# A macaron transformer block in fp32: c's rows turned by VectorE block transposes, and new orders over pairs of units

### Which function is being tuned?

```python
x = x + 0.5 * _L0_ffn_ref(_layernorm(x, axis=-1), ...)
x = x + _L0_attn_ref(_layernorm(x, axis=-1), Wq, Wk, Wv, Wo)
x = x + 0.5 * _L0_ffn_ref(_layernorm(x, axis=-1), ...)
# attention, for each block of 64 keys in order:
s = jnp.einsum('bhnqd,bhkd->bhnqk', qb, kj) * scale
m_new = jnp.maximum(m, s.max(axis=-1))
p = jnp.exp(s - m_new[..., None])
alpha = jnp.exp(m - m_new)
l_new = alpha * l + p.sum(axis=-1)
o_new = (alpha[..., None] * o + jnp.einsum('bhnqk,bhkd->bhnqd', p, vj)) / l_new[..., None]
```

### Which lines change?

The rows of c are turned by VectorE in place of TensorE: `ctile` holds 32 columns for each of its four tiles of queries, and four block transposes of 32 x 32 elements, each over 32 partitions and four tiles, write them into a spare part of `oT`, from which ScalarE copies them into `q_lc`. GpSimd adds two levels of each block's sum (64 to 32, and 32 to 16 values), so that VectorE's reduction reads half as much. The lists of TensorE, ScalarE, VectorE, GpSimd and the copies' queue are written out for a pair of units in place of a unit. Ahead of the first layer, the loads of its weights wait for the second batch of x, the loads of the attention's weights come after those, the router's weights are rounded without waiting for the others, VectorE's clearing of `rt` comes first, and the turning of x and the router's matmuls alternate by batch. The diff's core (the old lists stand in the kernel above):

```diff
+        ctT = [oT[HD + n * SUB:HD + (n + 1) * SUB, (B * PAIRS - 1) * S:B * PAIRS * S]
+               for n in range(2)]
...
-        ctile = sb("ctile", [P, QT, CR])
+        ctile = sb("ctile", [P, QT, SUB])
...
+            sp.wait_ge(w1_in_s, 16 * 2)
+            sp.wait_ge(w2_in_s, 16 * 2)
...
+            def pair_of_units(i, s):
+                p = pair(i, s + NU)
+                if s == 0 and is_turn(i) and is_turn(i + 1):
+                    load_xs((i + 1) // (H // NU))
+                if is_pair(p):
+                    sp.wait_ge(q_lo_s, p + 1)
+                    past(sp, sT_ps, QT * (unit(i, s) + 1))
+                    q_copies(s, 0, qk0_s)
+                    sp.wait_ge(k_lo_s, p + 1)
+                    k_copies(s, 0, qk0_s)
                 if s == 0 and is_turn(i):
                     past(sp, o_ps, pair(i, s))
                     v_copy(1)
...
+                if is_pair(p):
+                    past(sp, sT_ps, QT * (unit(i, s) + 2))
+                    q_copies(s + 1, 1, qk1_s)
+                    k_copies(s + 1, 1, qk1_s)
...
+                def halves(k, g):
+                    n = unit(i, s + k)
                     if is_unit(n):
                         pool.wait_ge(e_s, 2 * n + g + 1)
                         past(pool, bsum_s, 2 * n + g - 1)
                         ev = e_sb[:, g, :].rearrange("p (j k) -> p j k", k=BLK)
-                        pool.tensor_tensor(half[:, g, :, :], ev[:, :, 0:BLK // 2],
-                                           ev[:, :, BLK // 2:BLK], ALU.add).then_inc(half_s, 1)
-                    if g == 0 and job:
-                        split_lo(*job)
+                        hv = half[:, g, :, :]
+                        pool.tensor_tensor(hv, ev[:, :, 0:BLK // 2], ev[:, :, BLK // 2:BLK], ALU.add)\
+                            .then_inc(tree_s, 1)
+                        pool.wait_ge(tree_s, 2 * n + g + 1)
+                        pool.tensor_tensor(hv[:, :, 0:BLK // 4], hv[:, :, 0:BLK // 4],
+                                           hv[:, :, BLK // 4:BLK // 2], ALU.add).then_inc(half_s, 1)
+                job = v_split(i + 1) if s == 0 and is_turn(i + 1) else None
+                if job:
+                    split_hi(*job)
+                halves(2, 0)
+                if job:
+                    split_lo(*job)
+                job = qk_split(pair(i, s + 6)) if is_pair(pair(i, s + 6)) else None
+                if job:
+                    split_hi(*job)
+                halves(2, 1)
+                if job:
+                    split_lo(*job)
+                halves(3, 0)
+                halves(3, 1)
...
+            act.wait_ge(x_in_s[1], 16)
             act.dma_start(w_raw[:, 0:E * F].rearrange("d (e f) -> d e f", f=F),
...
-            act.wait_ge(w_in_s, 16 * 4)
             act.wait_ge(r_in_s, 32)
             nc.scalar.activation(router_hi[:, :], router_raw, ACT.Copy).then_inc(split_s, 1)
+            act.wait_ge(w1_in_s, 16 * 2)
...
                     if is_unit(u):
                         act.wait_ge(sT_ps, QT * u + k + 1)
-                        nc.scalar.activation(pTs[s % 2][:, k, :], psB[k % 2][:, :], ACT.Exp)\
+                        if u_k == 0 and k == QT // 2:
...
-                def c_rows():
+                def c_rows(k):
+                    m = unit(i, s + k)
                     if is_unit(m):
-                        act.wait_ge(cT_ps, m + 1)
-                        nc.scalar.activation(q_lc[(s + 1) % NU][HD:CR, :], psA[HD:CR, 0, :],
-                                             ACT.Copy).then_inc(cT_s, 1)
...
+                weighted(0, 0)
+                weighted(0, 1)
+                exps(2, 0)
+                logs(1)
+                q_hi()
+                exps(2, 1)
+                last_output()
+                weighted(0, 2)
+                weighted(0, 3)
+                c_rows(1)
+                k_hi()
+                weighted(1, 0)
+                weighted(1, 1)
+                exps(3, 0)
+                logs(2)
+                weighted(1, 2)
+                weighted(1, 3)
+                exps(3, 1)
+                c_rows(2)
+                v_part()
...
+            def first_normed():
+                for b in range(B):
+                    normed(0, b)
+                    if b >= 1:
+                        lo(0, b - 1)
+                lo(0, B - 1)
...
+                        past(dve, ln_in, m)
+                        V.tensor_reduce(bsum[:, g * 2 * NBLK:(g + 1) * 2 * NBLK],
+                                        half[:, g, :, 0:BLK // 4], AX.X, ALU.add).then_inc(bsum_s, 1)
...
-                    if is_unit(n):
-                        negated(g, maxima(g))
+                    step(V.tensor_tensor(ctile[:, :, 1 + NBLK:1 + 2 * NBLK].bitcast(fp32r), tiles(c),
+                                         ctile[:, :, 1:1 + NBLK], ALU.subtract))
+                def rows(k):
+                    m = unit(i, s + k)
+                    if is_unit(m):
+                        past(dve, cT_s, m - 1)
+                        to = ctT[k % 2].rearrange("r (t a i) -> r a t i", t=QT, i=SUB)
+                        for a in range(P // SUB):
+                            ins = V.transpose(to[:, a], ctile[a * SUB:(a + 1) * SUB, :, :])
+                        ins.then_inc(c_s, 1)
...
+                sums(1, 0)
+                prefix_maxima(1)
+                maxima(2, 0)
+                sums(1, 1)
+                differences(1)
+                running_sums(1)
+                maxima(2, 1)
+                weights(1)
+                q_lo()
+                prefix_maxima(2)
+                rows(1)
+                maxima(3, 0)
+                k_lo()
+                sums(2, 0)
+                sums(2, 1)
+                differences(2)
+                running_sums(2)
+                maxima(3, 1)
+                weights(2)
+                rows(2)
...
-                    turn_x(0, range(B))
-                    pe.wait_ge(router_s, 1)
+                    turn_x(0, range(1))
                 for b in range(B):
+                    if phase == 0:
+                        turn_x(0, range(b + 1, min(b + 2, B)))
...
-                    if g == 0:
-                        past(pe, cT_s, u + 1)
...
+                def first_products():
+                    if is_pair(pair(i, s)):
+                        pe.wait_ge(v_moved[s // 2], 16 * (i + 1))
+                        past(pe, o_s, pair(i, s))
+                        for k in range(QT // 2):
+                            pe.wait_ge(pT_s, QT * unit(i, s + 1) + k + 1)
+                            product(s // 2, k)
...
-                def turn_c():
-                    if not is_unit(m):
-                        return
-                    pe.wait_ge(c_s, m + 1)
-                    if is_unit(n):
-                        pe.wait_ge(e_s, 2 * n + 1)
-                    for q in range(QT):
-                        ins = T.transpose(psA[0:CR, 0, q * P:(q + 1) * P], ctile[:, q, :], ident[:, :])
-                    ins.then_inc(cT_ps, 1)
...
+                scoresT(0, 0)
+                scores(2, 0)
+                scoresT(0, 1)
+                add_c(0, 0)
+                add_c(0, 1)
+                scores(2, 1)
+                project_q()
+                scoresT(0, 2)
+                scoresT(0, 3)
+                last_products()
+                add_c(0, 2)
+                add_c(0, 3)
+                scores(3, 0)
+                project_k()
+                scoresT(1, 0)
+                scoresT(1, 1)
+                add_c(1, 0)
+                add_c(1, 1)
+                scores(3, 1)
+                scoresT(1, 2)
+                project_v()
+                scoresT(1, 3)
+                add_c(1, 2)
+                add_c(1, 3)
+                first_products()
```

More of the change, by code:

```diff
@@ L177, in macaron_kernel, with in_pairs @@
         TURNS = UNITS // NU
-        def in_slots(eng, slot, after={}):
+        def in_pairs(eng, pair_of_units, after=None):
             for i in (-1, 0):
[L181 to L184, removed]
+                for s in range(0, NU, 2):
+                    pair_of_units(i, s)
+                    if i < 0 and s == 0 and after:
+                        after()
             with eng.Fori(1, TURNS - 1) as i:
[L186 to L189, removed]
+                for s in range(0, NU, 2):
+                    pair_of_units(i, s)
+            for s in range(0, NU, 2):
+                pair_of_units(TURNS - 1, s)
         def unit(i, k):
@@ L423, in output, with pair_of_units, exps @@
                 nc.scalar.activation(oT[:, ds(p * S, S)], psY[:, :], ACT.Copy).then_inc(o_s, 1)
-            def slot(i, s):
-                u, m, n = unit(i, s), unit(i, s + 1), unit(i, s + 2)
-                def exps(g):
+            def pair_of_units(i, s):
+                def exps(k, g):
+                    n = unit(i, s + k)
                     if is_unit(n):
@@ L435, in exps, with weighted, q_hi @@
```

(142 more changed lines are left out.)

160 lines of the change are left out of this document (40 added, 120 removed).

### What does the profiler show before the change?

How to read it: one execution, slowest core, us unless ns; L and a number is a source line. 1 busy time by engine, 2 the same in 40 slices (tenths; PEclk the granted TensorE clock), 3 DMA queues, 4 the chain that set the end, 5 groups by cost and what they waited for, 6 DMA issues and landing times.

```text
span 756.0 us, 12852 instructions
## 1 busy us (share of the span) xinstructions
PE 683.9 (90%) x3176; PEld 432.7 (57%) x3176; DVE 521.6 (69%) x1511; ACT 468.7 (62%) x872; POOL 227.4 (30%) x254
## 2 busy tenths in 40 slices
PE   1599946899999999999999999999999998996997
PEld 1499934555555555555555555555555554445996
DVE  4677776767766767776776776776776674276776
ACT  1333324777777788777788778778777776123332
POOL 4200003344434344344333434334444432000000
PEclk9899969999999999999999999999999999997999
DMA  7000017354655445465453646445464540000000
GB/s 233 0 1 2 0 33 187 87 140 98 167 118 146 117 105 145 111 163 120 127 139 83 163 114 160 105 125 139 97 166 116 148 111 0 1 0 1 16 14 28
DMA packets 60307, 72.28 MB, mean 96 GB/s; under 512 B 7680, under 2 KB 31488, under 8 KB 60288
## 3 DMA queue, kind: packets, MB, share of 16 engines
q1 hardware_dynamic: 57632, 70.81, 37.2%
q10 hardware_dynamic: 2656, 1.25, 0.6%
HBM read 4.40 MB, written 1.05 MB: 7 GB/s over the span
## 4 chain that ended last, share of the span: by engine, by line
PE 63%; ACT 9%; issue 5%; DVE 3%; SPq 1%; POOL 1%; ACTq 1%; DMA 0%; POOLq 0%; DVEq 0%
PE psY L925 15%; PE psB L967 6%; PE psA L944 6%; PE psB L958 6%; PE psA L949 5%; ACT e_sb L434 5%; PE psA L1024 5%; PE psA L1080 3%; PE psB L871 3%; PE psM L838 3%; PE psM L836 3%; PE psM L837 3%; ACT q_lc L486 2%; PE psY L871 2%; PE psA L838 1%
## 5 line engine op out<-in xcount | busy, mean ns | idle before, releaser
L348 POOL TENSOR_TENSOR half<-e_sb 128x512 f32<-128x512 f32 x128 | 164.7, 1287 | 311.9 <-ACT e_sb L434 301.4
L434 ACT ACTIVATE e_sb<-psA,nm 128x512 f32<-128x512 f32 x256 | 161.1, 682 | 1.6 <-DVE nm L728 0.7
L721 DVE TENSOR_REDUCE bmax<-psA 128x16 f32<-128x1024 f32 x128 | 154.5, 1207 | 3.5 <-PE psA L949 3.5
L716 DVE TENSOR_REDUCE bsum<-half 128x16 f32<-128x512 f32 x128 | 87.1, 681 | 81.7 <-POOL half L348 79.6
L443 ACT ACTIVATE pT<-psB 128x512 f32<-128x512 f32 x256 | 139.4, 606 | 2.0 <-PE psB L967 2.0
L925 PE MATMUL psY<-pT,v_st 128*64 128x512 f32 x512 | 137.4, 617 | 0.7 <-ACT pT L443 0.7
L967 PE MATMUL psB<-q_lc,k_hb 81*128 81x512 f32 x256 | 95.2, 412 | 7.1 <-ACT q_lc L486 7.0
L958 PE MATMUL psB<-q_hh,k_hl 128*128 128x512 f32 x256 | 100.4, 432 | 0.1
L404 ACT ACTIVATE e_sb<-psA 128x512 f32<-128x512 f32 x72 | 42.6, 598 | 73.8 <-PE psA L838 71.3
L944 PE MATMUL psA<-k_hl,q_hh 128*128 128x512 f32 x256 | 84.2, 410 | 1.7 <-DMA k_hl<-qk_pair 1.7
L949 PE MATMUL psA<-k_hb,q_lc 65*128 65x512 f32 x256 | 81.1, 398 | 0.0
(11 more groups left out here) (131 smaller groups left out, 971.9 us busy)
## 6 DMA issues: line engine op xcount, KB each, us to landing
q_hh<-qk_pair SPq DMA_DIRECT2D x128, 128.0 KB, 2.3
k_hl<-qk_pair SPq DMA_DIRECT2D x128, 128.0 KB, 2.3
q_lc<-qk_pair SPq DMA_DIRECT2D x64, 128.0 KB, 2.4
k_hb<-qk_pair SPq DMA_DIRECT2D x64, 128.0 KB, 2.3
v_st<-v_next SPq DMA_DIRECT2D x32, 256.0 KB, 2.7
xs_hi<-xT_hi SPq DMA_DIRECT2D x15, 256.0 KB, 2.4
xs_lo<-xT_lo SPq DMA_DIRECT2D x15, 256.0 KB, 2.5
x<-in_L_attn_x SPq DMA_DIRECT2D x4, 256.0 KB, 4.8
```

Source lines behind the costliest of these rows:

```text
L348: pool.tensor_tensor(half[:, g, :, :], ev[:, :, 0:BLK // 2], ev[:, :, BLK // 2:BLK], ALU.add).then_inc(half_s, 1)
L434: ins = nc.scalar.activation(e_sb[:, g, (q % 2) * S:(q % 2 + 1) * S], psA[:, q, :], ACT.Exp, bias=nm[:, s % 2, q:q + 1])
L716: V.tensor_reduce(bsum[:, g * 2 * NBLK:(g + 1) * 2 * NBLK], half[:, g, :, :], AX.X, ALU.add).then_inc(bsum_s, 1)
L721: return post(V.tensor_reduce(bmax_n[:, g * 2 * NBLK:(g + 1) * 2 * NBLK], psA[:, 2 * g:2 * g + 2, :].rearrange("p t (j k) -> p (t j) k", k ...
```

### How fast was the old version?

| what | value |
|---|---|
| time, median of 3 runs | 759.54 us (757.91 to 760.03) |
| profiled execution, its own time | 757.83 us |
| profiled execution, span | 756.0 us |
| PE busy over the span | 683.9 us (90%) |
| DVE busy | 521.6 us (69%) |
| ACT busy | 468.7 us (62%) |
| POOL busy | 227.4 us (30%) |
| busy in 400.00 to 416.30, one pair of units | PE 15.73, DVE 11.58, ACT 12.59, POOL 6.15 us |
| busy in 0 to 19.00 | PE 3.08, DVE 9.32, ACT 3.30, POOL 9.44 us |

### What was predicted before the run?

TensorE's ordered list was taken as the attention's bound. Saving 1.5 us in each of 32 pairs gives 48 us, less 5 for first and last pairs; with 4 at the start, 759.5 - 43 - 4 = 712, stated as 714 us (696 to 740).

### What happened to the run time?

Slower: a run takes 2.2% more time than it did.

The kernel after takes 781.74 us (median of 4 runs, 771.00 to 799.13) against 758.72 us before (757.25 to 760.03). The ratio is 1.0217, with a 95% interval from 1.0144 to 1.0291: slower by 1.4 to 2.9%. It also varies far more than before, and the granted clock of TensorE goes largely with it: 771.00 us at a mean clock of 0.963, 775.22 at 0.951, 779.32 (one more execution) at 0.955, 788.26 at 0.937, 799.13 at 0.920 (before: 0.976 in the profiled execution).

A forecast was written before the change was run, and what follows sets the result against it.

The forecast's parts named there:

- should be hidden, and it has room: GpSimd's extra level of 256 elements, about 0.7 us after 1.29, covered by nearly half a pair of other TensorE work.
- VectorE's price: VectorE per attention pair: eight transposes about 1.8 us, four sums 1.0 us less, so busy time rises to about 12.5 us.
- TensorE's saving: TensorE per attention pair: 1.28 us from no longer turning c, and 0.9 us from shorter waiting.
- fewer waits: TensorE no longer waits for exponentials before turning c or holds scores for c's copy: 0.9 us of 2.4 per pair.
- The 1.28: Turning of c on TensorE (psA L1024), 7.5% of 17 us of the chain that ended last: 1.28 us.
- The 2.4 us: ScalarE's exponentials and copy of c, with issue gaps, in the chain: 14.2%, during which TensorE was said to wait.
- the forecast's 1.5 us: Net gain per attention pair: 2.2 us less on TensorE, minus 0.7 us lost to new waits at VectorE.
- The start: Ahead of the first layer: ScalarE idles 8.54 us for weights, TensorE waits until 23.04 for x; about 4 us go.
- The other side: Attention: later c misses TensorE's need, in-order VectorE and ScalarE stall, 0.6 us per pair beyond before: 775 us; slower 0.11.

### Why was the prediction wrong?

Forecast were 714 us (696 to 740); measured were 781.74 us, at a ratio to before of 1.0217, which is 775 us against 758.72.

**The main cause** is that VectorE's small instructions with two SBUF inputs are held up by GpSimd's additions. Eight of them make c for each unit (one head of one batch), and in the profiled execution their mean lengths add up to 1.29 us more per unit than before, 83 us of VectorE's time, in a list that TensorE waits for. With GpSimd as busy but writing constants in place of the block sums, the kernel of after takes 719.19 us: 56 us under the 775 us, and inside the forecast range. The same replacement in the kernel before changes nothing (759.09 us).

**The step that failed** was that GpSimd's added level "should be hidden, and it has room". It was priced as latency alone. As latency it cost little: the constants took GpSimd the same 2 us per half, and that kernel came within 5 us of the forecast, though TensorE still waited 33.2 us for c. What counted was when GpSimd reads. In the old lists ScalarE takes the logarithm ahead of the next exponentials, so VectorE makes c while GpSimd waits for them; adding the second level to the kernel before costs 4.5 us (764.25 against 759.72). The new ScalarE list takes the exponentials first (`exps(2, 0)`, then `logs(1)`), so GpSimd starts on them just as c's arithmetic begins, and the second level makes each stretch of reading 2.03 us instead of 1.29. That this order is the reason is read from the lists and from where the hold-up lies (the first instruction after the logarithm is the longest, 600 ns for 192); no run put `logs` first. The kernel of after with the second level alone undone takes 739.73 us.

**The clock multiplied it.** TensorE's waits for c's rows in `q_lc` grew from 7.0 us to 57.7 us, single ones to 3.0 us (gone are 15.2 us of waits for exponentials ahead of c's turning), and behind a wait of 1.70 us the granted clock fell to its lower level, 1.2 GHz, for some microseconds (0.50 from 376 to 380 us). By ScalarE's 24 instructions for a pair of units (16 exponentials, 2 logarithms, 2 copies of c, one each of q, k, v and the output), the profiled execution of after did a pair in 16.3 us in the windows with the full clock (280 to 320 and 560 to 640 us, 177 instructions in 120 us) and in 18.5 us in those at 0.87 (360 to 400, 440 to 480 and 520 to 560 us, 156 in 120 us). TensorE waited for c about as long in both kinds of window, but in other pieces: 10.9 us in 15 waits of at most 1.1 us in the first, 11.5 us in 7 waits of up to 2.1 us in the second. Of the 2.2 us between them, 0.3 us per pair is longer waiting; the rest comes with the lower clock, by these windows and not by an experiment. From 200 to 600 us the whole reads: before 16.3 us per pair, after 17.4, with one level 15.7, with GpSimd writing only 15.1. So in the windows at full clock the gain was gone, and the clock made a loss of it. The forecast had no term for the clock. How the 56 us divide between waits and clock no run shows, since the run with constants lacks the long waits and the low clock alike.

**VectorE's price** was half right. Its sums fell as estimated (0.68 to 0.42 us). The eight transposes per pair were put at 1.8 us, overlapped; they don't overlap and take 2.5 us (four in 1.25 us, 304 ns each, where TensorE turned the same c in 0.42 us, from the first start to the start of the next matmul). The Trainium skill, "VectorE: DVE Perf Modes", section "The three transpose paths", gives 311 ns for VectorE and 390 ns for TensorE at 128 x 128 in bf16; here VectorE needs about that for 32 x 128 in fp32. As the kernel stands this miss matters little: with three of the four transposes left out, after still takes 767.89 us. What it would matter without the hold-up no run shows, for in that one the hold-up grew as the transposes went.

**TensorE's saving** was put at 1.28 us per pair for the turning of c and 0.9 us for fewer waits. The 1.28 counts modelled ends: from the start of a turning to the start of the next matmul the trace of before has 0.42 us (403.84 to 404.26, and 412.17 to 412.59), 0.84 per pair. The 2.4 us "in which TensorE waits" were read off the chain, where TensorE was mostly still busy: from 400 to 417 us it idled 0.57 us. With GpSimd writing constants a pair took 15.1 us, against the 14.8 that the forecast's 1.5 us came to, and TensorE idled more than before, 1.16 us per pair after 0.56 (30.7 and 13.8 us of 200 to 600 us). So the sum came out nearly right there, while the gain by fewer waits isn't shown.

**The start** was put at 4 us and gave 0.7: the logits reach VectorE at 31.72 us, after 32.38. It met the same hold-up. The forecast had TensorE waiting for x until 23.04 us, and in before one scaling of x takes 1.92 us in place of 0.34, ending at 21.50, just past GpSimd's subtraction for the expert weights (18.53 to 21.42). With the weights earlier, this subtraction runs from 11.58 to 14.48, and a layer norm instruction of 16 elements lasts from 11.78 to 14.52, 2.74 us for 0.17, so that TensorE begins to turn x 1.1 us later than before (16.23 for 15.14). The matmuls ahead of the logits also ran at the lower clock until later: one starts 0.43 us after the other until 28.5 us, where before it was 0.23 us from 27.8 us on. The attention's first product comes 5.9 us later (144.3 for 138.4 us), with the clock at 0.68 from 118 to 144 us.

**The other side** was named as 775 us, by c coming late and engines stalling each other, and "slower" was given a chance of 0.11. TensorE did come to wait for c, but the way there was not the one named: latency was the only reason thought of, at 0.6 us per pair, while the hold-up is 2.6 us of VectorE per pair, with the clock on top. That its 775 us matches the time the ratio rests on is luck.

### What carries over to other kernels?

Before work is given to GpSimd, see what VectorE runs at that moment: in these traces its instructions with two SBUF inputs last until GpSimd's reading instruction ends, even one of 16 elements (2.74 us). In the trace the sign is a group whose mean rose while its shape didn't, and whose ends fall together with GpSimd's. If TensorE's list has waits like the 1.7 to 2.1 us ones here, price the lower clock behind them as well, and try parts of a change one by one: here the change less one of its parts is 2.4% faster than before, the whole 2.2% slower.

### What did the runs show that was not expected?

- The hold-up adapts: with 0.91 us of transposes per unit gone it grew from 1.29 to 1.70 us.
- VectorE's reductions (one input) and transposes keep their length beside GpSimd's additions (416 and 304 ns with additions and with constants), and GpSimd's own additions are not lengthened (1277 ns after, 1287 before).
- Moving work off TensorE can cost it more than it saves: with the old lists, 0.42 us per unit less on TensorE and 1.25 us more on VectorE made the kernel 67.5 us slower (827.25 us), at a clock of 0.92 from 200 to 600 us instead of 1.00.
